# Moving two routing products into larger products, and a weight transfer to the kernel's start

**Profiler page.** The page is one execution under the profiler, slowest core; times in us unless marked ns, Lnnn a source line. Parts: engine busy times, 40 slices in busy tenths (PEclk is TensorE's granted clock), DMA queues, the critical chain, the costliest instruction groups (busy, mean ns, idle before and its releaser), DMA issues.

```text
span 515.6 us, 23404 instructions
## 1 busy us (share of the span) xinstructions
PE 439.6 (85%) x10719; PEld 361.2 (70%) x10719; DVE 296.6 (58%) x657; ACT 208.1 (40%) x447; POOL 167.1 (32%) x153
## 2 busy tenths in 40 slices
PE   1578999989999799999999999996765569999992
PEld 1457768768777576877777787785653559999991
DVE  4556677487589238758947946925434414444341
ACT  1364564574375146537538535602112012222220
POOL 4723433153142305314233412503000054554421
PEclk9986899999999779999999999967766579999997
DMA  7300000000004700000000000000101567887720
GB/s 251 102 20 2 3 4 5 4 4 4 25 5 153 302 3 4 24 25 5 23 26 4 24 25 4 25 23 4 46 22 43 163 201 210 255 247 216 255 73 31
DMA packets 14703, 36.89 MB, mean 72 GB/s; under 512 B 2154, under 2 KB 7150, under 8 KB 14478
## 3 DMA queue, kind: packets, MB, share of 16 engines
q1 hardware_dynamic: 10862, 24.24, 14.5%
q0 software_dynamic: 3744, 11.15, 7.0%
HBM read 28.18 MB, written 7.21 MB: 69 GB/s over the span
## 4 chain that ended last, share of the span: by engine, by line
PE 67%; DVE 21%; ACT 4%; DMA 3%; issue 3%; POOL 0%; DVEq 0%; ACTq 0%; POOLq 0%
PE ps L1240 8%; PE ps L1250 8%; DVE arena L542 6%; PE ps L835 6%; PE ps L842 6%; PE ps L954 3%; PE ps L847 2%; PE ps L1094 2%; PE ps L1204 2%; PE ps L854 2%; PE ps L1219 1%; PE ps L894 1%; PE ps L929 1%; DVE arena L569 1%; PE ps L934 1%
## 5 line engine op out<-in xcount | busy, mean ns | idle before, releaser
L542 DVE SCALAR_TENSOR_TENSOR arena<-arena 128x256 f32<-128x256 f32 x96 | 58.4, 658 | 5.5 <-PE ps L894 4.5
L317 POOL DMA_INDIRECT arena<-kept,arena x23 | 22.1, 961 | 83.1 <-DVE arena L795 53.9
L1240 PEld LDWEIGHTS ps<-arena 128*128 128x128 f32 x368 | 46.1, 197 | 4.0 <-issue 2.8
L1240 PE MATMUL ps<-arena 128*128 128x128 f32 x368 | 46.6, 281 | 2.2 <-ACT arena L497 2.2
L1250 PE MATMUL ps<-arena 128*128 x184 | 43.6, 379 | 0.0
L835 PE MATMUL ps<-arena 128*128 128x256 f32 x128 | 37.3, 443 | 2.6 <-DVE arena L542 2.6
L497 ACT COPY arena<-ps 128x256 f32<-128x256 f32 x23 | 8.5, 371 | 71.4 <-PE ps L1229 71.4
L1250 PEld LDWEIGHTS ps<-arena 128*128 128x128 f32 x184 | 33.1, 190 | 4.0 <-issue 0.2
L842 PE MATMUL ps<-arena 128*128 128x256 f32 x128 | 35.0, 420 | 0.0
L835 PEld LDWEIGHTS ps<-arena 128*128 128x128 f32 x128 | 26.9, 220 | 8.2 <-issue 3.1
L285 POOL TENSOR_TENSOR arena<-arena 128x512 f32<-128x512 f32 x8 | 8.3, 1042 | 70.0 <-ACT arena L377 70.0
(11 more groups left out here) (276 smaller groups left out, 1070.3 us busy)
## 6 DMA issues: line engine op xcount, KB each, us to landing
arena<-W SPq DMA_DIRECT2D x23, 514.0 KB, 4.6
kept<-arena SPq DMA_DIRECT2D x16, 256.0 KB, 2.5
arena<-W SPq DMA_DIRECT2D x8, 512.0 KB, 7.1
arena<-W SPq DMA_DIRECT2D x4, 256.0 KB, 4.6
arena<-b SPq DMA_DIRECT2D x1, 1024.0 KB, 11.9
arena<-consts SPq DMA_DIRECT2D x1, 822.0 KB, 4.9
arena<-kept,arena POOLq DMA_INDIRECT x23, 3.9
out<-arena POOLq DMA_INDIRECT x23, 4.4
```

What stands on the lines that cost most here:

```text
L317: pool.indirect_dma_start(out=x_s[q % XB].rearrange("p w x -> p (w x)"), out_offset=None, in_=kept[:, :], in_offset=bass.IndirectOffsetOnA ...
L542: last = V.scalar_tensor_tensor(out=mix[j % 3][:, p, :], in0=xx[:, p].rearrange("p b t -> p (b t)"), scalar=mixed_by[MIXES[j]][:, p:p + 1] ...
L1240: last = mm(ps[:, 2 + b, m * 128:(m + 1) * 128], W1_s[q % WB][:, p * HID + m * 128:p * HID + (m + 1) * 128], x_sT[b][:, p, :], start=p == ...
```

**Timings so far.**

- median of 3 executions: 515.95 us (513.99 to 521.0)
- the profiled execution: 517.4 us, of which the span is 515.6
- TensorE matmul busy: 439.6 us, 85% of the span
- VectorE, ScalarE, GpSimd busy: 58%, 40%, 32%
- mean granted TensorE clock: 0.904 of full speed
- chain that ended last: TensorE 67%, VectorE 21%, ScalarE 4%, DMA 3%, issue 3%

**Reference program.**

```
h = table[tokens] + bias                             # 2048 rows of 256
h = h + attn(layernorm(h))                           # RWKV-7 time mixing, 4 heads of 64
h = h + ffn(layernorm(h))                            # 8 experts, the best one for each token

attn:  r, k, v, w, a, g from products of shifted mixes of the input; a state S per head,
       S = S*w + (S a) b' + v k';  y = S r;  z = (groupnorm(y) + rt) * g;  return z @ Wo
ffn:   logits = (x @ w_red) @ wg_n.T                 # 8 numbers per token
       idx = argmax(logits); score = max(softmax(logits))
       o = (gelu(x @ W1[idx] + b1[idx]) @ W2[idx] + b2[idx]) * score
```

**Modification.** The embedding's logits become two more products in P.lv: stationary the 8 columns of `wl`, moving xT, into partitions 32 to 39 of the same bank; ScalarE copies them transposed (`low_x`), and TensorE turns them back in P.rt with two small transposes into spare columns of bank 1, where ScalarE scales them into `from_x`. Step R.X is gone. z's logits become eight more columns of Wo (`wo_sb`, 264 columns), so that the output product writes 264 columns per tile, one tile to a bank (banks 6 and 7; 2 and 3 for slabs 6 and 7, whose transposes go to bank 0). SyncE asks for `W2` and `b2` as soon as the rows of the second slab have landed. N.xn:6 goes behind O.sq:7, and the wait for the last scatters goes from GpSimd to SyncE.

```diff
@@ order
-Q.X0:0 F.xn:2 P.norm:1 O.red:-1 Q.T0:0 P.v:1 R.X:1 Q.X1:0 P.lv:1 Q.T1:0 P.lwa:1 ...
+Q.X0:0 F.xn:2 P.norm:1 O.red:-1 Q.T0:0 P.v:1 Q.X1:0 P.lv:1 Q.T1:0 P.lwa:1 ...
-N.xn:6 Q.A0:7 R.M:5 Q.S0:7 Q.W1:7 R.M:6 Q.A1:7 Q.S1:7 O.sq:7 O.red:7 ...
+Q.A0:7 R.M:5 Q.S0:7 Q.W1:7 R.M:6 Q.A1:7 Q.S1:7 O.sq:7 N.xn:6 O.red:7 ...
@@ SyncE
-            keep(0)
+            sp.wait_ge(s["rows_in1"], 16 * CH)
             for e in range(E):
                 sp.dma_start(W2_sb[:, e * HC * C:(e + 1) * HC * C], W2[e]).then_inc(s["w2_in"], 16)
             sp.dma_start(b2_sb, b2[:, :]).then_inc(s["b2_in"], 16)
-            for i in range(1, SLABS):
+            for i in range(SLABS):
                 keep(i)
...
+            for b in range(2):
+                sp.wait_ge(s[f"o_out{b}"], 16 * ((SORTED + 1 - b) // 2))
@@ GpSimd
-            for b in range(2):
-                pool.wait_ge(s[f"o_out{b}"], 16 * ((SORTED + 1 - b) // 2))
@@ ScalarE P.lv
+                    A.copy(low_x[32:32 + E, :], ps[32:32 + E, 0, 0:NT])
                     A.copy(low_v[0:32, :], ps[0:32, 0, 0:NT]).then_inc(s["lv_ok"], 1)
-                    for c in range(CH):
-                        last = A.activation(from_x[:, i * CH + c, :], ps[:, 0, C + c * E:C + (c + 1) * E], ACT.Identity, scale=std1[:, i * CH + c:i * CH + c + 1])
-                    last.then_inc(s["lx_ok"], 1)
@@ ScalarE P.rt
+                    for c in range(CH):
+                        A.activation(from_x[:, i * CH + c, :], ps[:, 1, 16 + c * E:16 + (c + 1) * E], ACT.Identity, scale=std1[:, i * CH + c:i * CH + c + 1])
                     A.copy(rt, ps[:, 1, 0:UN]).then_inc(s["rt_ok"], 1)
@@ VectorE O.out
-                    dve.wait_ge(s["lx_ok"], n)
-                    dve.wait_ge(s["lz_ps"], n)
-                    V.tensor_tensor(logits[:, rows, :], ps[:, 6, C:C + CH * E].rearrange("p (t e) -> p t e", e=E), from_x[:, rows, :], ALU.add)
+                    at = 2 if i >= SLABS - 2 else 6
+                    dve.wait_ge(s["rt_ok"], n)
+                    dve.wait_ge(s["o_ps"], n)
+                    V.tensor_tensor(logits[:, rows, :], ps[:, at:at + CH, C:C + E], from_x[:, rows, :], ALU.add)
@@ TensorE F.xT
-                    after(pe, "lx_ok", i)
+                    after(pe, "lv_ok", i)
@@ TensorE R.X and P.lv
-                    for c in range(CH):
-                        for p in range(2):
-                            mul(ps[:, 0, C + c * E:C + (c + 1) * E], xT[:, p, c + 1, :], wl[:, p, :], start=p == 0, stop=p == 1)
                     for kt in range(2):
-                        last = mul(ps[0:32, 0, 0:NT], v1_sb[:, kt, :], mix[2][:, kt, :], start=kt == 0, stop=kt == 1)
+                        mul(ps[0:32, 0, 0:NT], v1_sb[:, kt, :], mix[2][:, kt, :], start=kt == 0, stop=kt == 1)
+                        last = mul(ps[32:32 + E, 0, 0:NT], wl[:, kt, :], xT[:, kt, 1:CH + 1, :].rearrange("p c t -> p (c t)"), start=kt == 0, stop=kt == 1)
@@ TensorE P.rt
+                        nc.tensor.transpose(ps[:, 1, 16 + c * E:16 + (c + 1) * E], low_x[32:32 + E, c * 128:(c + 1) * 128], ident[32:32 + E, 32:32 + E])
@@ TensorE P.tokk
-                    pe.wait_ge(s["lx_ok"], n)
@@ TensorE O.zT
+                    if i == SLABS - 2:
+                        pe.wait_ge(s["g_ok"], SLABS)
@@ TensorE O.out
-                    if i == SLABS - 2:
-                        pe.wait_ge(s["t_ok"], 4 * SLABS - 1)
-                    else:
-                        after(pe, "s_ok0", i + 2, 1 * SLABS)
+                    if i < SLABS - 2:
+                        after(pe, "s_ok0", i + 2)
+                    if i == SLABS - 1:
+                        pe.wait_ge(s["slab_ok"], i)
                     pe.wait_ge(s["zT_ok"], n)
-                    after(pe, "logits_ok", i)
                     for c in range(CH):
-                        for p in range(2):
-                            last = mul(ps[:, 6, C + c * E:C + (c + 1) * E], zT[:, p, c * 128:(c + 1) * 128], wz[:, p, :], start=p == 0, stop=p == 1)
-                    last.then_inc(s["lz_ps"], 1)
-                    by_token(w_sb["o"], zT, 3 if i == SLABS - 2 else 7).then_inc(s["o_ps"], 1)
+                        for kt in range(2):
+                            last = mul(ps[:, at + c, 0:C + E], zT[:, kt, c * 128:(c + 1) * 128], wo_sb[:, kt, :], start=kt == 0, stop=kt == 1)
+                    last.then_inc(s["o_ps"], 1)
```

More of the change, by code:

```diff
@@ L40 @@
 ORDER = """E.norm:3 E.turn:3 E.fold:3 E.mean:3
-Q.X0:0 F.xn:2 P.norm:1 O.red:-1 Q.T0:0 P.v:1 R.X:1 Q.X1:0 P.lv:1 Q.T1:0 P.lwa:1 F.xT:2 O.yn:-1 N.st:-2
+Q.X0:0 F.xn:2 P.norm:1 O.red:-1 Q.T0:0 P.v:1 Q.X1:0 P.lv:1 Q.T1:0 P.lwa:1 F.xT:2 O.yn:-1 N.st:-2
 Q.X2:0 P.vga:1 F.xx:2 Q.T2:0 P.key:1 P.wup:1 Q.W0:0 O.zT:-1 P.lg:1 E.out:1 N.rs:-2 Q.X3:0 P.cum:1 P.vc:1 N.lm:-2 P.decay:1 N.xn:-2
@@ L45 @@
 LAST = """Q.X0:7 O.red:6 O.yn:6 Q.T0:7 N.st:5 Q.X1:7 N.rs:5 N.lm:5 Q.T1:7 O.zT:6 N.xn:5 Q.X2:7 Q.T2:7 Q.W0:7 O.out:6 O.add:6 Q.X3:7 N.st:6 Q.T3:7 N.rs:6 N.lm:6
-N.xn:6 Q.A0:7 R.M:5 Q.S0:7 Q.W1:7 R.M:6 Q.A1:7 Q.S1:7 O.sq:7 O.red:7 O.yn:7 O.zT:7 O.out:7 R.M:7 O.add:7 N.st:7 N.rs:7 N.lm:7 N.xn:7""".split()
+Q.A0:7 R.M:5 Q.S0:7 Q.W1:7 R.M:6 Q.A1:7 Q.S1:7 O.sq:7 N.xn:6 O.red:7 O.yn:7 O.zT:7 O.out:7 R.M:7 O.add:7 N.st:7 N.rs:7 N.lm:7 N.xn:7""".split()
 CHOICES = {5: (0, 0, 12), 6: (1, 12, 14), 7: (2, 14, 16)}
@@ L146, in build @@
         attn_end = at[0]
-        woT, wz = carve(2, 2, 128), carve(2, E)
-        from_x, std1 = carve(TILES, E), carve(TILES)
+        woT = carve(2, 2, 128)
+        from_x, std1, low_x = carve(TILES, E), carve(TILES), carve(NT)
         W2_sb = carve(E * HC * C)
@@ L679, in emit @@
                     rows = slice(i * CH, (i + 1) * CH)
-                    dve.wait_ge(s["lx_ok"], n)
-                    dve.wait_ge(s["lz_ps"], n)
-                    V.tensor_tensor(logits[:, rows, :], ps[:, 6, C:C + CH * E].rearrange("p (t e) -> p t e", e=E), from_x[:, rows, :], ALU.add).then_inc(s["logits_ok"], 1)
+                    at = 2 if i >= SLABS - 2 else 6
+                    dve.wait_ge(s["rt_ok"], n)
+                    dve.wait_ge(s["o_ps"], n)
+                    V.tensor_tensor(logits[:, rows, :], ps[:, at:at + CH, C:C + E], from_x[:, rows, :], ALU.add).then_inc(s["logits_ok"], 1)
                 elif step == "O.add":
@@ L685, in emit @@
                     dve.wait_ge(s["o_ps"], n)
-                    rows = res[:, i * CH:(i + 1) * CH, :].rearrange("p t c -> p (t c)")
-                    V.tensor_tensor(rows, ps[:, 3 if i == SLABS - 2 else 7, :], rows, ALU.add).then_inc(s["slab_ok"], 1)
+                    at = 2 if i >= SLABS - 2 else 6
+                    rows = res[:, i * CH:(i + 1) * CH, :]
+                    V.tensor_tensor(rows, ps[:, at:at + CH, 0:C], rows, ALU.add).then_inc(s["slab_ok"], 1)
                 elif step == "N.st":
@@ L1164, in emit @@
                     pe.wait_ge(s["z_ok"], n)
+                    if i == SLABS - 2:
+                        pe.wait_ge(s["g_ok"], SLABS)
                     for p in range(2):
                         for c in range(CH):
-                            last = nc.tensor.transpose(ps[:, 3 if i == SLABS - 2 else 7, p * NT + c * 128:p * NT + (c + 1) * 128], z[:, c, p * 128:(p + 1) * 128], ident)
+                            last = nc.tensor.transpose(ps[:, 0 if i >= SLABS - 2 else 7, p * NT + c * 128:p * NT + (c + 1) * 128], z[:, c, p * 128:(p + 1) * 128], ident)
                     last.then_inc(s["zT_ps"], 1)
```

18 lines of the change are left out of this document (9 added, 9 removed).

**After the run.** New time over old: 0.954, so faster.

The changed kernel takes 494.99 us (median of 4, 489.66 to 496.96), the kernel before 518.45 in the same comparison (4 executions): ratio 0.954, 95% interval 0.943 to 0.965. That is faster; 492 was forecast, within 486 to 503. The profiled execution took 496.96, with a span of 495.2; its chain is 77% TensorE and 9% VectorE, where it was 67% and 21%.

A forecast was written before the change was run, and what follows sets the result against it. TensorE was taken to bound each turn except a VectorE stretch from P.lv to P.rt. Terms 9.1 + 2.8 + 8.9 + 2.5 + 1.5 = 24.8 off 517.4 gave 492.6, stated as 492 us, range 486 to 503.

The forecast's parts named there:

- TensorE's own work, 1.44 a turn: TensorE in the turns: R.X and z's logits go, less what replaces them; 1.44 a full turn, 9.1 us in all.
- the pair: Value and embedding products in P.lv run side by side, costing 0.03; rival, in sequence at 1.0: 499 us, chance 0.10.
- z's columns: z's logits as output product columns: 0.99 saved less 0.06 for the wider product, 0.93 a turn.
- The transposes: Two small transposes added in P.rt on TensorE: 0.24 to 0.34 a turn, taken as 0.25.
- GpSimd's port, 0.4 a turn: mixed(5) on VectorE starts before GpSimd: 0.4 a turn, 2.8 in all (0 to 6.1); rival, full gain: 489, chance 0.08.
- W2, 8.9: Early W2 transfer removes two long turns' excess, 8.9 us (bounds 0 and 8.9); rival, in vain: 501, chance 0.15.
- Turns "all alike", no issue wait above 0.5: Sign in the profile: turns 1 to 5 of 38 to 39.3 us, no such wait in the second and third.
- The fall of the clock: Granted clocks below 1 in turns 1 to 5 would refute; rival, it falls in every turn: 522, chance 0.05.
- Tail, 2.5: Tail edits (O.out:6, N.xn:6, O.out:7) together gain 2.5 us, between 0.7 and 3.2.
- N.xn:6's move: In the tail, Q.A0:7's copy no longer waits behind the DMA and N.xn:6: 1.7 us gained.
- the delay of O.red:7: In the tail, N.xn:6 now stands ahead of O.red:7's two small activations: 0.4 us lost (0 to 1.1).
- End, 1.5: At the program's end, GpSimd's DRAIN begins earlier without the wait for the scatters: 1.5 us gained.

The follow-up runs named there:

- port: Kernel before plus one wait: GpSimd's first operation behind the values (L285) begins only when VectorE has made mixed(5); 508.24 us, ratio 0.991.
- series: Changed kernel with the embedding's product writing the same 32 array columns as the value product, so the pair can't run side by side; 502.71 us, ratio 0.9735.
- series_port: Changed kernel with the pair in the same array columns, and GpSimd's first operation (L288) waiting for mixed(5); 496.39 us, ratio 0.960.
- w2_early: Kernel before with only W2 and b2 asked for once the second slab's rows are in; 508.16 us, ratio 0.992.
- z_only: Kernel before with z's logits columns and tail edits, W2 early and the last wait on SyncE, embedding's logits as before; 500.34 us, ratio 0.978.
- z_alone: Kernel before with z's logits columns and the tail's edits alone, W2 late, last wait on GpSimd; 511.82 us, ratio 0.989.
- w2_late: Changed kernel with W2 and b2 asked for in their old place, behind keep(0); 501.37 us, ratio 0.969.
- pool_wait: Changed kernel with the last wait for the scatters back on GpSimd; 497.41 us, ratio 0.964.
- nxn_old: Changed kernel with N.xn:6 in its old place in the tail, ahead of Q.A0:7; 496.12 us, ratio 0.960.
- embed: Kernel before with the embedding's logits part alone: R.X out, the pair in P.lv, two transposes in P.rt; 509.56 us, ratio 0.995.
- spread: Changed kernel with W2's eight loads asked for two by two behind keep(0) to keep(3); 499.47 us, ratio 0.963.

**Why the prediction was right, point by point.**

- **TensorE's own work, 1.44 a turn: right.** Turn against the same turn at the full clock, busy time fell by 0.94, 1.73 and 1.11 (first, fourth and fifth). R.X and the pair: side by side, as forecast from P.lwa. z's columns: 0.93 forecast, 0.85 to 1.09 measured. The output product's records span 2.05 where they spanned 1.98, so the eight columns cost 0.07 (0.06 forecast); the chain's 1.83 in the earlier trace rows leaves out its first 0.15, which ran beside z's logits. The transposes took 0.29 in the place of 0.25. The Trainium skill ("TensorE: Matmul & The Clock Gate", section "The mechanism") says that a weight load overlaps a running matmul only where the row groups differ, which would have left the pair's loads bare; the eight records in 1.06 disagree with that once more.
- **GpSimd's port, 0.4 a turn: too small.** This is the term that was mis-sized. I halved 0.87 on the ground that VectorE's next operations would meet GpSimd instead. They don't; mixed(5) gives its whole 0.83, and one of two later collisions goes too. TensorE's pauses fell by 1.2 to 1.6 in undisturbed turns. Port shows this without any change on TensorE (1.8 in its turn, 4.7 us in time, 2.6 to 6.7), series against series_port shows it on the changed kernel (1.5 in a turn; 1.4 per cent in time, 7 us, 2 to 12 by the two intervals). The Trainium skill ("SBUF — State Buffer", section "SBUF: two separate sides") says that the first to start holds the pair for its whole instruction and the other fully blocks; series, where 0.07 decides, agrees for VectorE's side to within 0.2 (its two operations end at 228.09; GpSimd's end at 227.41 plus 0.88 would be 228.29). GpSimd's 1.04 never grew, so no run shows the other side.
- **W2, 8.9: the cause right, the size that of one execution.** The two turns stood 8.9 over undisturbed ones before; that went whole in w2_early (9.2), but in the changed kernel they still stand 1.3 and 3.4 over 37.77, by late instructions without the transfer and one fall of the clock. In timed runs W2's place is worth 4.0 in w2_early (2.2 to 5.7). Z_only against z_alone (3.8 without the DRAIN) and w2_late against pool_wait and nxn_old of its group (2.5 and 4.8 by the ratios) point the same way, each within its noise. The kernel before ranges from 508.6 to 522.0 within one group of 21 executions; which of them had these stalls is not known. Nothing is lost at the start: it is 58.7 in the changed kernel, 57.4 in w2_early and 56.3 in z_only (both early), 59.3 in w2_late.
- **Turns "all alike", no issue wait above 0.5: wrong.** TensorE, which now waits for nobody, meets late instructions: 1.43, 1.00 and 1.50 of pauses in three of the five turns above. Those of the second and third turn sit at the same line (L1001, 0.8 and 1.0) in the changed kernel, nxn_old and pool_wait, so the program sets the place; the 0.94 of the fifth (L1086) has a packet of instructions that took 1.77 to land beside a transfer of `keep`, where most take 0.9 to 1.4. The fall of the clock behind the one of 1.0 is what the prediction named as a thing that would make it wrong; it came once, not in every turn, and the turn is 3.4 longer with the wait.
- **Tail, 2.5: gained 4.8 with turn 6, where 4.3 was forecast with that turn; its parts are not all told apart.** N.xn:6's move gave 0.84 instead of 1.7, since the DMA that it waits for held it only 0.40 in nxn_old and 1.37 before; the delay of O.red:7 cost 0.12 instead of 0.4. The rest moves with the mean clock of the tail: 81.6 at 0.85 in w2_early and 86.3 at 0.76 in port, two kernels whose tails have the same steps as before. So O.out:6 and O.out:7, both at half clock in the changed kernel (3.9 each, where O.out:6 with z's logits took 2.9 at the full clock before), are not sized.
- **End, 1.5: right**, 1.6. It doesn't show in its stage, where the 25 us behind the routing had a mean clock of 0.51 (0.67 before) and an issue wait of 1.5.

So 492 came near 495 in part by luck, with two errors against each other: W2 some 5 too high in the median, the port 2 to 4 too low in time (4.7 and 7 for 2.8), and late instructions took a part back. The parts don't add up to the whole in time: w2_early, embed and z_alone give 4.0, 2.6 and 5.9 by their ratios, the DRAIN 1.6, together 14 where the whole gives 23 (18 to 30 by its interval). The port's gain is in that sum only by way of embed, and the record shows what goes with embed's small gain in time. In the 21 executions of before in its group the time goes with the mean granted clock, 4.2 us for 0.01 (correlation -0.94); their median clock is 0.911, that of embed's ten executions 0.899. By that slope embed would be some 5 faster at the clock of before, 8 in all (an estimate from these figures), nearer to what its turns say. Why its clock is lower is open. No version tried is faster than the changed kernel: series_port and nxn_old, at 0.960, lie within its interval.

**What to carry to other kernels.**

Where two engines share a port and one starts 0.07 us or less behind the other, look first at who could start a little later at no cost: one wait on GpSimd gave 1.8 a turn with no work removed. A stall that stands in one execution of a program is a bound and not a mean; price it by the executions' spread. Put a large transfer where TensorE has little to issue: W2 cost 8.9 in the loop of one execution, and nothing that these runs show at the start. When the engine that bounds a loop stops waiting for others, its instructions can become its next wait, as here.

**What was unexpected of the hardware.**

- A lateness of 0.07 (226.44 against 226.37) made VectorE's two operations 1.65 long in the place of 0.88, while GpSimd's took 1.04 in either case.
- TensorE's instructions come late without any transfer near: 0.8 and 1.0 at L1001, at DMA shares of 0.06 in these turns. Under W2's bursts (shares of 0.90 and 0.99 in spread) the long waits are 1.1 to 2.8, and the instruction packet that ends one starts 5.5 to 8.3 us behind the last, in the place of some 4.
- A DRAIN of GpSimd entered before the last scatter takes 6.42 and ends 5.22 after it; entered behind a wait it takes 5.2 and ends 6.83 after it.
- The clock fell in a turn of w2_early in which no issue wait over 0.5 stands. Two waits for VectorE, 0.7 and 0.5, lie ahead of the fall; the same turn of the kernel before has 0.5 and 0.5 and no fall. What made it fall was not found.
